# Flamingo block with routed experts: bias rows, paired PV, split exponentials and a hand-written order

### What does this kernel compute?

```
x: (2, 512, 128) f32, ctx: (2, 154, 96) f32, 16 heads of D = 8, 8 experts, top-1
q = layernorm(x) @ Wq + bq;  k = ctx @ Wk + bk;  v = ctx @ Wv + bv
attn = softmax(clip(q k^T * 8**-0.5, -1e4, 1e4))
x = x + tanh(g_xattn) * ((attn @ v) @ Wo + bo)
z = layernorm(x);  p = softmax(z @ gate_w);  e = argmax(p);  w = max(p)
x = x + tanh(g_ffn) * w * (gelu(z @ w1[e] + b1[e]) @ w2[e] + b2[e])
```

### What does the change do?

Four parts are rebuilt together.

- Fill: bk and bv become a last row of Wk and Wv, against a row of ones in the turned context; spread weights put the left k and v into place in the matmul, so masks and adds on VectorE go. Slots of the k stack that hold equal parts are written by one broadcast copy. The v tiles, the spread of the first shift and halves of the large copies move between engines.
- Order: `plan` reads a hand-written list.
- Attention: exponentials take 512 columns at a time; PV handles eight heads in one PSUM tile, each head in 16 columns instead of 32; the left scores are two accumulated matmuls of full width instead of two halves side by side.
- Tail and experts: statistics, routing, normalisation and weights become separate steps over 6 and 2 tiles, six tiles are ranked early, the rank and inverse steps are part of the order, and gathers are issued ahead of the branch. The gelu reads PSUM in four chunks and adds b1 as its bias; the weighted b2 and residual are added up ahead of the second matmul's result.

The core of the diff:

```diff
+ORDER = """
+w0.11 c0 k0 l0 w1.2 x0 q0 kT0 lf0 w0.8 qT0 kL0
+m0.0 m0.1 m0.2 kT1 m0.3 m0.4 q1 m0.5 m0.6 f0 m0.7 v0 m0.8 qT1 m0.9 n0 m1.0 m1.1 sh0
+s0.0 s0.1 m1.2 s0.2 s0.3 x1 m1.3 s0.4 s0.5 m1.4 s0.6 s0.7 q2 m1.5 s0.8 s0.9 m1.6 s0.10 s0.11 m1.7
+s0.12 s0.13 qT2 m1.8 s0.14 s0.15 m1.9 pv0.0 s0.16 s0.17 m2.0 m2.1 sh1 s0.18 s0.19
+s1.0 s1.1 m2.2 s1.2 s1.3 sp1 pv0.1 m2.3 tu0.0 s1.4 s1.5 q3 m2.4 s1.6 s1.7 m2.5 tu0.1 g0 s1.8 s1.9 m2.6 s1.10 s1.11 m2.7
+qT3 s1.12 s1.13 m2.8 s1.14 s1.15 m2.9 pv1.0 s1.16 s1.17 m3.0 m3.1 sh2 s1.18 s1.19
+s2.0 s2.1 m3.2 s2.2 s2.3 sp2 pv1.1 m3.3 tu1.0 s2.4 s2.5 m3.4 s2.6 s2.7 m3.5 tu1.1 s2.8 s2.9 m3.6 ba0 s2.10 s2.11 m3.7
+s2.12 s2.13 m3.8 s2.14 s2.15 m3.9 pv2.0 s2.16 s2.17 sh3 s2.18 s2.19
+s3.0 s3.1 s3.2 s3.3 sp3 ou0 pv2.1 st0 s3.4 s3.5 ba1 s3.6 s3.7 tu2.0 s3.8 s3.9 ou1 s3.10 s3.11 st1 tu2.1 s3.12 s3.13
+s3.14 s3.15 ba2 pv3.0 ro0 s3.16 s3.17 s3.18 s3.19 ou2 st2 tu3.0 ro1 pv3.1 no0 tu3.1 ba3 er0 wt0 ou3 ro2 st3
+rk0 w1.5 sl0 no1 pl0 wt1 la0 in0 w2.6 ta3 fi0 ch3 w3.11
+"""
+
...
+RT = ((0, TB), (TB, T - UT), (T - UT, T))
+TE = T - UT
+NT = ((0, TE), (TE, T))
+WIDE = ("ctxT", "xT", "v", "fold0", "fold1", "kT", "qT", "shift")
+RING = ("k", "k2", "q", "kLT", "max", "turn", "back", "check", "out")
 
...
+                    src = bank[:].bitcast(BF16).rearrange("p (h q) -> p h q", h=H)
+                    nc.scalar.activation(kT[:, u, 0:4], src[:, 0:4], ACT.Copy).then_inc(kT_quarter, 1)
+                    if u == 0:
+                        act.wait_ge(kT_half, 1)
+                        nc.scalar.activation(kT[:, u, 4:8], src[:, 4:8], ACT.Copy).then_inc(wide_free, 1)
+                    else:
+                        nc.scalar.activation(kT[:, u, 4:], src[:, 4:], ACT.Copy).then_inc(wide_free, 1)
...
+                        nc.scalar.activation(qT[STK:P, 0:2, 0:UQ], src, ACT.Copy).then_inc(shift_begun, 1)
+                        nc.scalar.activation(qT[STK:P, 2:, 0:UQ], src[:, 0:1].to_broadcast([P - STK, PR - 2, UQ]), ACT.Copy
+                                             ).then_inc(wide_free, 1)
...
+                    for par in range(2):
+                        src = bank[:, 0:C].rearrange("p (r a d) -> p r a d", a=2, d=D)[:, :, par:par + 1, :]
+                        nc.scalar.activation(main_slots(0, 2, 3, 1)[par], src.to_broadcast([P, PR, 3, D]), ACT.Copy
+                                             ).then_inc(k0_ready, 1)
...
+                    done = exps[w]
+                    probs = pt[:, done % NPT].rearrange("p c q -> p (c q)")
+                    if quarter == 1:
+                        act.wait_ge(half_full, done + 1)
+                        if done >= NPT:
+
+                            act.wait_ge(pv_full, (4 * (done - NPT) + 3) // 10 + 1)
+                        nc.scalar.activation(probs[:, 0:512], pa[w.place][:, 0:512], ACT.Exp, scale=SCALE).then_inc(half_free, 1)
                     if quarter == 3:
                         act.wait_ge(wide_full, w.turn)
-                        done = exps[w]
-                        if done >= NPT:
-
-                            act.wait_ge(pv_full, (4 * (done - NPT) + 3) // 5 + 1)
-                        nc.scalar.activation(pt[:, done % NPT].rearrange("p c q -> p (c q)"), pa[w.place][:],
-                                             ACT.Exp, scale=SCALE).then_inc(wide_free, 1)
+                        nc.scalar.activation(probs[:, 512:], pa[w.place][:, 512:], ACT.Exp, scale=SCALE).then_inc(wide_free, 1)
+                elif kind == "v":
...
+                    act.wait_ge(cleared_v, 2)
+                    o = v[:].rearrange("p b h m -> p (b h m)")
+                    o = bass.AP(o.tensor, o.offset, [list(o.ap[0]), [64, NB * PR], [48, 2], [1, DV]])
+                    nc.scalar.activation(o, bank[:, 0:NB * H * DV].rearrange("p (r a m) -> p r a m", a=2, m=DV), ACT.Copy
+                                         ).then_inc(v_main, 1)
+                    nc.scalar.activation(vL[:, :, :, 0:DV].rearrange("p b h m -> p (b h) m"),
+                                         bank[:, 512:512 + NB * H * DV].rearrange("p (h m) -> p h m", m=DV), ACT.Copy
+                                         ).then_inc(wide_free, 1)
...
-                act.wait_ge(hb_ready, i + 1)
+                act.wait_ge(b1c_ready, i + 1)
                 if i >= 2:
                     act.wait_ge(y_ps, i - 1)
-                nc.scalar.activation(hT[:, i % 2], hb[:, i % 2], ACT.Gelu).then_inc(hidden_ready, 1)
-
-            used = blocks_used(act)
+                for c in range(FC):
+                    act.wait_ge(h_ps, FC * i + c + 1)
+                    nc.scalar.activation(hT[:, i % 2, c * P:(c + 1) * P], pa[i % 2][:, c * P:(c + 1) * P], ACT.Gelu,
+                                         bias=b1c[:, i % 4, c:c + 1]).then_inc(hidden_ready, 1)
+
...
+            pool.wait_ge(rows_out, 16 * len(NT))
+            pool.wait_ge(index_ready, 1)
             for i in range(AHEAD):
                 gather(i)
+            pool.wait_ge(ring_free, odd_known)
+            with pool.If(pool.value_load(odd[0:1, 0:1], min_val=0, max_val=P * P) > 0):
+                for r in range(len(NT)):
+                    inverse_std2(r, 1)
+                pool.wait_ge(rows_out, 2 * 16 * len(NT))
+                pool.wait_ge(index_ready, 4)
+                pool.wait_ge(expert_ready, 4)
+                for i in range(AHEAD):
+                    pool.wait_ge(gathered[i], 16)
+                    gather(i)
             used = blocks_used(pool)
             pool.wait_ge(index_ready, 2)
...
+            def early(n):
+
+                dve.wait_ge(rank_ps, 2 * n + 1)
+                got = pv[:, 0:TE * E].rearrange("p (t e) -> p t e", e=E)
+                nc.vector.tensor_tensor(sl[:, 0:TE, :], got, oh[:, 0:TE, :], ALU.mult).then_inc(rank_read, 1)
+                dve.wait_ge(rank_read, n + 1)
+                link(nc.vector.tensor_reduce(slot[:, 0:TE], sl[:, 0:TE, :], AX.X, ALU.add))
+                link(nc.vector.tensor_tensor(ge[:, 0:TE, 0:TE], slot[:, 0:TE].unsqueeze(2).to_broadcast([P, TE, TE]),
+                                             hi128[:, 1:TE + 1].unsqueeze(1).to_broadcast([P, TE, TE]), ALU.is_ge))
+                link(nc.vector.tensor_reduce(hs[:, 0:TE], ge[:, 0:TE, 0:TE], AX.X, ALU.add))
+                link(nc.vector.scalar_tensor_tensor(lo[:, 0:TE], hs[:, 0:TE], -float(P), slot[:, 0:TE], ALU.mult, ALU.add))
+                for t in range(TE):
+                    nc.vector.tensor_scalar(olo[:, t, :], iob[:], lo[:, t:t + 1], None, ALU.is_equal).then_inc(olo_ready, 1)
+
...
+                    src = bank[:, 0:C].rearrange("p (r a d) -> p r a d", a=2, d=D)
+                    rest = kr[:, 0].rearrange("p (r a d) -> p r a d", a=2, d=D)
+                    dve.wait_ge(k0_ready, 2)
+                    for par in range(2):
+                        last = nc.vector.tensor_tensor(rest[:, :, par, :], src[:, :, par, :],
+                                                       main_slots(0, 2, 1, 1)[par][:, :, 0, :], ALU.subtract)
+                    last.then_inc(ring_free, 1)
                     dve.wait_ge(ring_free, freed[r])
...
-                    got = bank[:, 0:UT * P].rearrange("p (a m) -> p a m", m=32)
-                    m = G * u + n
-                    rc = rcs[:, UT * J * m:UT * J * m + UT * J].rearrange("p (t j) -> p t j", j=J)
-                    link(nc.vector.reciprocal(rcs[:, UT * J * m:UT * J * m + UT * J], got[:, :, D]))
-                    for t in range(UT):
-                        last = nc.vector.tensor_tensor(
-                            ot[:, u % 2, t, 32 * n:32 * n + 32].rearrange("p (j d) -> p j d", d=D),
-                            got[:, J * t:J * t + J, 0:D], rc[:, t].unsqueeze(2).to_broadcast([P, J, D]), ALU.mult)
-                    last.then_inc(ring_free, 1)
+                    got = bank[:, 0:UT * P].rearrange("p (a m) -> p a m", m=16)
+                    m, heads = M * u + n, UT * 2 * J
+                    rc = rcs[:, heads * m:heads * m + heads]
+                    link(nc.vector.reciprocal(rc, got[:, :, D]))
+                    nc.vector.tensor_tensor(
+                        ot[:, u % 2, :, 64 * n:64 * n + 64].rearrange("p t (h d) -> p t h d", d=D),
+                        got.rearrange("p (t h) m -> p t h m", t=UT)[:, :, :, 0:D],
+                        rc.rearrange("p (t h) -> p t h", t=UT).unsqueeze(3).to_broadcast([P, UT, 2 * J, D]),
+                        ALU.mult).then_inc(ring_free, 1)
                 elif kind == "tally":
...
+            def weighted_bias(i):
+
+                dve.wait_ge(gathered[i], 16)
                 if i >= 2:
-                    dve.wait_ge(h_ps, i - 1)
-                src = w1[:].rearrange("d e f -> d (e f)")[:, bass.ds(ex[i] * FF, FF)]
-                nc.vector.tensor_copy(w1c[:, i % 2, :], src).then_inc(w1c_ready, 1)
+                    dve.wait_ge(yo_ready, i - 1)
+                if i < AT_ONCE:
+                    dve.wait_ge(b2c_ready, AT_ONCE)
```

(134 more changed lines are left out.)

707 lines of the change are left out of this document (392 added, 315 removed).

### What does the profiler show before the change?

How to read it: one execution, slowest core, us unless ns; L and a number is a source line. 1 busy time by engine, 2 the same in 40 slices (tenths; PEclk the granted TensorE clock), 3 DMA queues, 4 the chain that set the end, 5 groups by cost and what they waited for, 6 DMA issues and landing times.

```text
span 155.3 us, 2926 instructions
## 1 busy us (share of the span) xinstructions
PE 118.0 (76%) x890; PEld 79.7 (51%) x890; DVE 100.8 (65%) x334; ACT 62.3 (40%) x115; POOL 49.9 (32%) x107
## 2 busy tenths in 40 slices
PE   6778559896599969996999975786369991899510
PEld 2263437474375546553554533323069991899410
DVE  4459887689856698898697384687023843848510
ACT  3112932137778758762478541040002520425100
POOL 7604269039600000020002020200774175464650
PEclk9987996559779999997899998579955999689985
DMA  4619998000000000002000201020344021120100
GB/s 120 123 50 378 299 337 215 0 0 0 4 0 0 0 2 4 0 0 74 0 2 0 70 4 70 0 70 4 72 111 104 2 64 55 40 57 10 34 19 10
DMA packets 10466, 9.34 MB, mean 60 GB/s; under 512 B 1638, under 2 KB 8775, under 8 KB 10447
## 3 DMA queue, kind: packets, MB, share of 16 engines
q1 hardware_dynamic: 9136, 6.84, 15.0%
q0 software_dynamic: 960, 2.15, 5.4%
q10 hardware_dynamic: 350, 0.12, 0.3%
HBM read 7.50 MB, written 1.87 MB: 60 GB/s over the span
## 4 chain that ended last, share of the span: by engine, by line
PE 44%; DVE 29%; issue 8%; POOL 7%; ACT 4%; DMA 3%; another core or an unknown queue 2%; POOLq 1%; DVEq 0%; ACTq 0%
PE wide L1331 9%; DVE max_main L804 5%; PE pv L1199 5%; PE ring L1160 5%; PE ring L1341 5%; PE wide L1180 4%; PE pv L1196 4%; POOL out_x L664 3%; DMA q_stack_T<-rows,gather_index 3%; DVE x_normed L700 2%; PE ring L1206 2%; PE ring L1223 2%; PE wide L1139 2%; PE wide L1183 2%
## 5 line engine op out<-in xcount | busy, mean ns | idle before, releaser
L804 DVE TENSOR_REDUCE max_main<-ring 128x4 f32<-128x512 f32 x32 | 20.9, 684 | 5.4 <-PE ring L1160 5.4
L478 ACT ACTIVATE probs_T<-wide 128x1024 f32<-128x1024 f32 x20 | 20.4, 1022 | 8.4 <-PE wide L1180 7.4
L1331 PE MATMUL wide<-gathered_T,q_stack 128*128 128x128 f32 x96 | 16.2, 325 | 3.8 <-ACT gathered_T L523 3.7
L1180 PE MATMUL wide<-q_stack_T,k_stack_T 128*128 128x256 bf16 x64 | 16.0, 292 | 1.9 <-DVE q_stack_T L713 1.9
L1331 PEld LDWEIGHTS wide<-gathered_T,q_stack 128*128 128x128 f32 x96 | 15.0, 237 | 4.5 <-ACT gathered_T L523 4.1
L664 POOL DMA_INDIRECT out_x<-q_stack,scatter_index x12 | 12.2, 1015 | 15.1 <-DVE q_stack L1009 11.1
L659 POOL DMA_INDIRECT q_stack_T<-rows,gather_index x12 | 11.8, 983 | 11.2 <-DVE scatter_index L924 7.8
L1341 PE MATMUL ring<-w,q_stack 128*128 x96 | 13.9, 291 | 1.7 <-DVE q_stack L1004 0.9
L1160 PE MATMUL ring<-k_stack_T,q_stack_T 96*128 96x256 bf16 x64 | 13.2, 308 | 2.6 <-ACT q_stack_T L452 2.2
L627 POOL TENSOR_SCALAR var_eps<-mean_var 128x2 f32<-128x2 f32 x4 | 0.9, 225 | 41.4 <-DVE mean_var L872 41.4
L1341 PEld LDWEIGHTS ring<-w,q_stack 128*128 128x128 f32 x96 | 12.6, 204 | 2.2 <-issue 2.1
(11 more groups left out here) (204 smaller groups left out, 221.6 us busy)
## 6 DMA issues: line engine op xcount, KB each, us to landing
w<-in_L_ffn_w SPq DMA_DIRECT2D x2, 1024.0 KB, 9.0
w<-in_L_ffn_w SPq DMA_DIRECT2D x8, 256.0 KB, 7.6
rows<-row SPq DMA_DIRECT2D x4, 264.0 KB, 2.2
x_sb<-in_x SPq DMA_DIRECT2D x2, 256.0 KB, 5.2
b<-in_L_ffn_b SPq DMA_DIRECT2D x1, 512.0 KB, 7.6
q_stack_T<-rows,gather_index POOLq DMA_INDIRECT x12, 3.4
out_x<-q_stack,scatter_index POOLq DMA_INDIRECT x12
context<-in_ctx ACTq DMA_DIRECT2D x1, 96.0 KB
```

The lines of the kernel that those rows point to most:

```text
L478: nc.scalar.activation(pt[:, done % NPT].rearrange("p c q -> p (c q)"), pa[w.place][:], ACT.Exp, scale=SCALE).then_inc(wide_free, 1)
L804: nc.vector.tensor_reduce(mm[:, t, 4 * part:4 * part + 4], bank[:].rearrange("p (h k) -> p h k", k=P), AX.X, ALU.max).then_inc(ring_free, 1)
L1180: last = nc.tensor.matmul(o, kT[:, b, h, :], qT[:, h // 2, uq], start=True, stop=True)
L1331: last = nc.tensor.matmul(pa[i % 2][:, c * P:(c + 1) * P], w1c[:, i % 2, c * P:(c + 1) * P], xgT[:, i % 2], start=True, stop=True)
```

### How fast was the old version?

| | |
|---|---|
| time, median of 3 | 154.99 us (154.75 to 156.83) |
| profiled execution, its own time / span | 157.06 us / 155.3 us |
| mean granted TensorE clock | 0.863 |
| busy: PE, PEld, DVE, ACT, POOL | 118.0, 79.7, 100.8, 62.3, 49.9 us |
| first maximum matmul starts | 19.71 us |
| first shift is turned | 29.85 us |
| VectorE on the v tiles | 33.36 to 37.29 us |
| last PV group ends | 92.84 us |
| first gather on POOL, first turn of gathered rows | 108.39 us, 113.98 us |
| last of 12 scatters starts on POOL | 149.88 us |

### What was predicted before the run?

Bounds in turn: a serial chain before attention, TensorE during it, a serial chain with the experts' pipeline after it. 155.0 - 3 - 5 - 4.6 - 3.5 - 2 = 136.9, with 1.6 put back for overlaps: 138.5 us, range 132 to 147.

### What happened to the run time?

The edit saved 14.0% of the run time.

The changed kernel takes 134.27 us (median of 10 runs, 133.18 to 136.93) against 156.96 us of the kernel before in the same series (154.75 to 158.87): a ratio of 0.860, 95% interval 0.854 to 0.866. Ratios and intervals leave out executions that ran over 1.5% above the fastest of their kernel, so they differ a little from the quotient of the medians. The profiled span is 132.8 us against 155.3, so 22.5 us are to be explained.

The account below looks back on a forecast made before the run.

Parts of the forecast that it names:

- PV in pairs: In attention, a pair of PV groups takes 1.71 us instead of 2.00, eight times: 2.3 us saved.
- 2.3 + 3.0: In attention, 2.3 us from cheaper PV pairs plus 3.0 us from eight turns fewer at 0.37 us.
- The left scores: In attention, left scores now run one after the other, estimated to give 0.7 us back.
- The start of attention: Before the second score group, v tiles and spread leave VectorE for ScalarE, second q stack goes before the shift: 5 us.
- the feared way: In attention, clock falls from 0.93 to about 0.68, adding 17.6 us: 156.1 us; within 2% 0.05, slower 0.04.
- The fill: Before attention, a bias row, broadcast copies and copies split between two engines take about 3 us from the chain.
- The tail: Behind attention, up to the first gather: early ranks, split routing and no waiting for the branch take 3.5 us.
- ranking early: Behind attention, early ranks count as one part of the 3.5 us saving, with no size of their own.
- a gather in front of the branch: Behind attention, not waiting for the branch counts as one part of the 3.5 us, with no size of its own.
- The experts: In the experts, TensorE's work per block stays and only latency goes, mostly in last blocks behind branches: 2 us.
- a shorter chain from PSUM to gelu: In the experts, part of the latency expected to go, within the 2 us, with no size of its own.
- its two terms: For attention, 5 us from its start and 4.6 us from TensorE's work in PV, turns and left scores.

### Why was the prediction right?

**Main cause.** The change took 14% (ratio 0.860, from about 157 to 134 us), and 15.4 of the 22.5 us between the two traces lie between the first turned shift and the last PV. TensorE is the bound there: its busy time fell from 55.6 to 41.6 us, its idle time only from 7.4 to 6.0. With only PV (the product of the probabilities and v) put back to groups of four heads, that stretch was 9.2 us longer and the kernel took 147.05 us. With only the old start of attention (order, first spread and left v work) the stretch was 7.8 us longer and the kernel took 139.99 us. With both it took 149.33 us, and the stretch was 63.2 us long, as in the kernel before (63.0). These two parts make up the gain in attention. What was left of the gain, about 6 us, lies mostly in the fill: the first shift was still turned 5.95 us earlier than before. The prediction said 138.5 us, range 132 to 147, and read TensorE as the bound of attention. That is what the runs show. Its terms were sized less well than their sum.

**PV in pairs: right step, too small.** The prediction priced a pair of groups at 1.71 us against 2.00 for two single groups, by doubling the 0.57 us that eight passes of the main part take. The trace shows 0.57 us for the eight left passes and 0.86 for sixteen main ones, 1.43 in all. The numbers fit 0.215 us for each time the array is filled by 256 columns of f32 (one full-width pass, or four of 32 columns side by side) and 0.14 us once, where the array goes from full width to 32 columns: 0.43 = 2 x 0.215, 0.57 = 2 x 0.215 + 0.14, 0.86 = 4 x 0.215. By this fit a group paid that step each time, a pair pays it once. The Trainium skill, in "TensorEngine Tiling (Array Packing)", section Tiling Modes, says that a change of tiling mode drains TensorE; the 0.14 us of these traces agree with that. By the chain, pairs with their turn save 8 x (2.74 - 1.77) = 7.8 us, where the prediction had 2.3 + 3.0. The left scores, for which it put back 0.7 us, took 1.5 us more (4.9 to 6.4). With PV undone alone the stretch grew by 9.2 us, all of it busy TensorE; about 0.9 us of that is clock, by an estimate from 5.20 us of busy time at the lower level against 3.33.

**The start of attention: right size, mechanism mostly another.** The prediction counted 5 us because VectorE (v tiles, first spread) held the scores. Undoing it cost 5.9 us, but TensorE waited just 0.21 us for the spread. In the kernel before, where VectorE copied the v tiles too, it waited 1.89 us at that place, so VectorE's hold was real but under half of the 5 us there. 7.0 us of the 7.8 that the stretch grew by was busy TensorE. Projections and turns of the second q stack, the second k stack and v, which the new order runs in the gaps between the first maxima, came back behind the shift: about 3.4 us of work, and about 3.6 us (an estimate) because TensorE did 10.59 us of its work in the stretch at the lower clock level, against 3.33 in the changed kernel. Whether the order itself lowered the clock no run separates.

**The clock: the feared way did not come.** The risk named was a clock of 0.68 in attention with fewer warming matmuls. It rose, from 0.91 to 0.96 in that stretch and from 0.863 to 0.932 over the profiled span. By the time that TensorE was busy at the lower level, 10.94 us before and 3.33 after, and with instructions taking about twice as long there (0.43 us against 0.22 for two scores), the clock is some 3.8 us of the 14.0 us of busy time, an estimate. With PV and the start both put back the clock was 0.95 and the stretch still 63.2 us long, so the clock alone does not explain attention.

**The fill: 3 us predicted, 4.6 us found.** The prediction counted 3 us for bias rows, broadcast copies and copies split between two engines. The first maximum starts at 15.08 instead of 19.71 us. From there to the shift the kernels need 10.1 and 10.2 us, the new one with 98 matmuls instead of 52 in it, at a clock of 1.00 instead of 0.72. The work moved ahead of the shift is not free: with the old order it was turned 1.8 us earlier still (23.48 against 25.25). Which part of the new fill gave how much stays open; no run undid one.

**The tail: 3.5 us predicted, nothing found.** From the last PV to the first gather it took 15.55 and now 14.30 us, but from the first gather to the first turn of gathered rows 3.34 and now 4.85, so that the way to that turn is 18.89 and now 19.15 us. Two steps failed. The first is that ranking early would shorten the way. VectorE's busy time up to the gather is the same, 10.82 and 10.91 us. The early ranks were meant to run beside the chain, but VectorE works in order, and they stand ahead of the instruction that adds the last output projection. From the timeline of the changed kernel (start, us, engine, line; some rows of VectorE):

```profile
75.36 0.20 DVE L796 TENSOR_TENSOR slot_of_expert<-pv,one_hot 128x48 f32<-128x48 f32 x1
...
76.48 1.07 DVE L804 TENSOR_SCALAR slot_one_hot<-iota_b,slot_in_block 128x128 bf16<-128x128 bf16 x6
...
77.84 0.49 DVE L1035 SCALAR_TENSOR_TENSOR row<-ring,tanh_gates,x_plus_bias 128x272 f32<-128x272 f32 x1
```

The matmuls that this last one reads were over at 76.24 us (0.70 us from 75.54), so it started 1.6 us late.

The second is that a gather in front of the branch would bring its rows to TensorE sooner. In the kernel before, and in the trace of a kernel with the gathers put back behind the branch, TensorE waited for the rows and turned them 3.34 and 3.25 us after the first gather. In the changed kernel the turn comes 4.85 us after it, and TensorE stood still for 1.84 us ahead of it, waiting for nothing that the profile shows:

```profile
91.99 0.30 PE L1500 MATMUL pv<-ident_f,q_stack_T 128*128 128x128 f32 x1 [1.84 <-issue]
```

With the gathers behind the branch the first gather was 1.6 us later and the turn of its rows followed it 1.6 us sooner, so nothing changed up to there (19.17 and 19.15 us); this stands on one trace of each. What delays the turn stays open: it came 4.84 to 4.85 us after the first gather in four more of the kernels, though TensorE's unexplained pause ahead of it was 1.15 to 1.90 us, and 8.60 us after it, with a pause of 4.65, in the one with PV alone put back.

**The experts: 2 us predicted, 0.8 us found.** From the first turn of gathered rows to the last scatter it took 38.15 and now 37.33 us. TensorE's busy time in it fell from 29.04 to 27.21 us at a clock of 0.95 instead of 0.87, so the clock may explain it all. The step that failed is that a shorter chain from PSUM to gelu would show. With the old gelu path put back the kernel took 134.61 us, the same within the interval. The stage holds TensorE's 0.89 us halves and idle stretches that no engine's wait explains. The chain of waits of the changed kernel:

```profile
95.53 3.29 another core or an unknown queue
...
108.99 1.56 another core or an unknown queue
```

The kernel before had one of 3.61 us. What is behind them stays open. A packet of an instruction queue falls into the first of these stretches (95.5 to 96.0 us), none into the second. The Trainium skill, in "Runtime: NRT & Kernel Launch", section Instruction fetch mechanics, says that a sequencer fetches its next 16 KiB block by its own DMA queue and that this is mostly hidden; whether it is hidden in this stage no run here shows.

**A gain that was not counted.** From the start of the last scatter to the end it took 5.42 us and now 3.48. The waits for the scatters moved from GpSimd, which also issues them, to the idle SyncE. That is read from the traces and the code; no run undid it. The halved exponentials gained nothing that can be measured: with 1024 columns at once the kernel took 134.53 us.

### What carries over to other kernels?

Where TensorE is busy nearly all the time (here 88% of attention), count the times its array is filled, not the instructions: a left part that occupies few columns should share a fill with its neighbour, and one more instruction in the same column mode is cheaper than the first. Work of a later stage is cheap in the gaps of a stage that waits for VectorE (here the first shift came 1.8 us later for it), and has its full price behind it (here 7.8 us, about half of them by the clock). In a stretch bound by one in-order engine, work made "early" only helps if a wait stands where it is put. And add up the stretches between landmarks before believing a sum, with the same event at both ends in both traces. Here attention gave 5.8 us more than its two terms, the fill 1.6 more, the tail 3.8 less and the experts 1.2 less, and 1.9 us came at the end that nobody had counted; the total (with 1.6 us put back for overlaps) was off by 4.2.

### What was unexpected in the hardware?

Two tiny VectorE instructions of the kernel before lasted over a microsecond, while their neighbours of the same shape took 0.2 to 0.26 us. VectorE and then GpSimd in that time:

```profile
34.23 0.25 DVE L798 TENSOR_SCALAR v_left<-v_left_f,left_mask 128x64 f32<-128x64 f32 x1
34.39 1.24 DVE L799 COPY v_left<-left_mask 128x8 f32<-128x8 f32 x1
35.55 1.33 DVE L798 TENSOR_SCALAR v_left<-v_left_f,left_mask 128x64 f32<-128x64 f32 x1
36.80 0.26 DVE L799 COPY v_left<-left_mask 128x8 f32<-128x8 f32 x1
```

```profile
34.34 2.48 POOL L605 TENSOR_TENSOR x_plus_bias<-x_sb,bias_rows 128x512 f32<-128x512 f32 x2
```

The two long ones end about where GpSimd's two tensor-tensor instructions end (34.34 us and 1.24 us each). The run with the old start of attention shows it again: instructions of 1.11 and 1.26 us at 27.95 and 29.06 us on VectorE, beside GpSimd's two from 27.75 to 30.27 us. In the changed kernel three maxima that VectorE reads from PSUM ran beside the same two GpSimd instructions and were not held (1.92 us for three, from 26.01 us). VectorE's work on the v tiles took 3.9 us in the kernel before; without the two holds of about 1 us each it would have taken about 2, an estimate. The Trainium skill, in "GPSIMD Engine Reference", section Specifications, says that GpSimd shares its SBUF interfaces with VectorE and that they contend when VectorE is in a 2-port mode or reads two SBUF inputs; the traces agree that they contend. The instructions held here, of 1.11 to 1.33 us, are a copy and tensor_scalar operations with one tensor input each; which mode they ran in the profile does not show.
